# A decoder layer on one core: the order of the first two batches' keys, and batch 0's queries placed by 0/1 products

### Which function is being tuned?

```python
x = x + self_attn(layernorm(x))          # x: [16, 128, 256]; causal over the 16 positions, 16 heads of 16
x = x + cross_attn(layernorm(x), ctx)    # per batch of 16; below
x = x + ffn(layernorm(x))                # 704 hidden, gated

# cross attention of one batch: 128 features, 16 heads of 8, 256 queries and 256 keys
q = Wq @ target + bq;  k = Wk @ source + bk;  v = Wv @ source + bv
dot = einsum('bhdt,bhds->bhts', q, k) / sqrt(8)
dot = mask * dot - (1 - mask) * 1e6
out = einsum('bhts,bhds->bhdt', softmax(dot, -1) * mask, v)
```

### Which lines change?

Batch 0's queries no longer pass through DRAM: for each of its eight score steps TensorE multiplies the six terms q6[:, c, :] by 0/1 bf16 matrices (`lift`) and adds them up in a PSUM bank, and ScalarE copies 48 rows for each half of the heads into qs[0]. Their mask rows alone are loaded from DRAM. Batch 0's key projection is done in the last tile of stage 1; batch 1's split, store and load of keys move to slots -9 to -7 (the load was in slot 4); batches 1 and 2 have a buffer of their own for q's six terms (q6_next). Some of the keep_busy products go. The diff, cut: the allocation of `lift`, and on GpSimd the same switch to `k_step`, `q_due` and `q6_of` in two more places, are left out.

```diff
+def k_step(slot, offset, first):
+    return 1 if slot == first else (None if due(slot, offset) == 1 else due(slot, offset))
 def pair_at(slot, offset):
...
         k6, _ = part(small, 10 * E, [P, NT, E], BF16)
+        q6_next, _ = part(small, 13 * E, [P, NT, E], BF16)
         qs = ring("qs", [P, 8, E], BF16)
...
         res, x2 = (views(mid, (9 + 3 * i) * E, [P, E], RING) for i in range(2))
+        def q6_of(n):
+            return q6_next if n in (1, 2) else q6
...
-                n = q_due(t, -7)
+                if t == -19:
+                    for s in range(2):
+                        sp.dma_start(qs[0][64 * s + MASK_ROW:64 * s + ROWS, :, :],
+                                     q_dram[0, 8 * s:8 * s + 8, MASK_ROW:ROWS].rearrange("h r t -> r h t")
+                                     ).then_inc(sem("q_loaded0"), 16)
+                n = q_due(t, -7) or None
                 if n is not None:
                     r = n % RING
                     at_least(sp, sem("t_full"), 16 * (n - RING + 1))
-                    sp.wait_ge(sem("q_stored"), 16 * (n + 1))
+                    sp.wait_ge(sem("q_stored"), 16 * n)
                     for s in range(2):
...
-                n = due(t, -14)
+                n = k_step(t, -14, -8)
                 if n is not None:
...
-                n = 0 if t == -12 else due(t, -4) or None
-                if n is not None:
+                n = {-12: 0, -7: 1}.get(t, due(t, -4) or None)
+                if n is not None and not (n == 1 and t == 4):
                     r = n % RING
...
-                n = q_due(t, -9)
+                n = q_due(t, -9) or None
                 if n is not None:
                     sp.wait_ge(sem("q_lo_set"), n + 1)
                     sp.dma_start(q_dram[n].rearrange("h r t -> h (r t)")[:, 0:MASK_ROW * E]
                                  .rearrange("h (d c) -> h d c", d=DH2),
-                                 q6.rearrange("p n t -> p (n t)")).then_inc(sem("q_stored"), 16)
+                                 q6_of(n).rearrange("p n t -> p (n t)")).then_inc(sem("q_stored"), 16)
...
+                if y and not b:
+                    if number(y) == TILES - 1:
+                        pe.wait_ge(sem("w2_loaded"), 16 * 8)
+                        pe.wait_ge(sem("pt1_set"), 3 * TILES - 1)
+                        pe.wait_ge(sem("prob1_ready"), 4 * TILES)
+                        nc.tensor.transpose(bank[4][:, 0:2 * L], mask_rows[:], ident[0:2 * L, 0:2 * L]).then_inc(sem("mcol_full"), 1)
+                        pe.wait_ge(sem("c_loaded0"), 16)
+                        mm(bank[0][:, 0:E], wk2[:], c_in[0][:], start=True, stop=True).then_inc(sem("k_full"), 1)
                 if a:
...
                 last.then_inc(sem("pv2_done"), 1)
+            def lifted(k):
+                if k == 0:
+                    pe.wait_ge(sem("lift_set"), 2)
+                    pe.wait_ge(sem("q_lo_set"), 1)
+                at_least(pe, sem("q_placed"), k - 1)
+                for c in range(NT):
+                    last = mm(bank[4 + k % 2][:, 0:E], lift[:, k, NT - 1 - c:NT - 1 - c + P], q6[:, c, :],
+                              start=c == 0, stop=c == NT - 1)
+                last.then_inc(sem("q_lifted"), 1)
...
                     r = n % RING
+                    if n == 0:
+                        if 1 <= k < SLOTS - 1:
+                            lifted(k + 1)
+                        pe.wait_ge(sem("q_placed"), k + 1)
                     if k == 0:
...
-                if t in (2, 3, 5, 6, 7, 9):
+                if t in (7, 9):
                     keep_busy(1, 256)
...
                     last.then_inc(sem("v_full"), 1)
-                    if n == 0:
-                        keep_busy(3, 512)
...
                     gate_up(n, 0, 1)
+                if t == -8:
+                    lifted(0)
+                if t == -6:
+                    lifted(1)
...
                     mm(bank[6][:, 0:E], wq2[:], xn2[n % RING][:], start=True, stop=True).then_inc(sem("q_full"), 1)
-                m = k_due(t, -20)
+                m = k_due(t, -20) or None
                 if m is not None:
...
                     keep_busy(3, 512)
-                elif m == 2:
-                    keep_busy(1, 512)
-                elif n in (0, 1):
-                    keep_busy(4, 512)
+                elif n == 0:
+                    keep_busy(3, 512)
...
+            def q_placed(k):
+                act.wait_ge(sem("q_lifted"), k + 1)
+                for s in range(2):
+                    part = slice(64 * s, 64 * s + MASK_ROW)
+                    last = nc.scalar.copy(qs[0][part, k, :], bank[4 + k % 2][part, 0:E])
+                last.then_inc(sem("q_placed"), 1)
+            def k_middle(n):
+                act.wait_ge(sem("k_rest_set"), n + 1)
+                nc.scalar.copy(k6[:, 3:6:2, :], kr[:].unsqueeze(1).broadcast_to([P, 2, E])).then_inc(sem("k_mid_set"), 1)
             def tanh(n, group):
...
+                if t == -8:
+                    q_placed(0)
+                if t == -5:
+                    q_placed(1)
+                if 1 <= t < SLOTS - 1:
+                    q_placed(t + 1)
+                if t == -8:
+                    k_middle(1)
                 n = q_due(t, -11)
                 if n is not None:
                     act.wait_ge(sem("qf_set"), n + 1)
-                    at_least(act, sem("q_stored"), 16 * n)
-                    nc.scalar.copy(q6[:, 2:5, :], qf[:].unsqueeze(1).broadcast_to([P, 3, E])).then_inc(sem("q_hi_set"), 1)
+                    if n == 3:
+                        act.wait_ge(sem("q_lifted"), SLOTS)
+                    at_least(act, sem("q_stored"), 16 * (n - 1))
+                    nc.scalar.copy(q6_of(n)[:, 2:5, :], qf[:].unsqueeze(1).broadcast_to([P, 3, E])).then_inc(sem("q_hi_set"), 1)
                 n = q_due(t, -10)
                 if n is not None:
                     act.wait_ge(sem("q_rest_set"), n + 1)
-                    nc.scalar.copy(q6[:, 1:6:4, :], qr[:].unsqueeze(1).broadcast_to([P, 2, E])).then_inc(sem("q_mid_set"), 1)
+                    nc.scalar.copy(q6_of(n)[:, 1:6:4, :], qr[:].unsqueeze(1).broadcast_to([P, 2, E])).then_inc(sem("q_mid_set"), 1)
...
-                n = due(t, -16)
-                if n is not None:
+                n = k_step(t, -16, -9)
+                if n is not None:
+                    if n == 0:
+                        act.wait_ge(sem("pv1_done"), TILES)
                     act.wait_ge(sem("kf_set"), n + 1)
                     at_least(act, sem("k_stored"), 16 * n)
                     nc.scalar.copy(k6[:, 0:3, :], kf[:].unsqueeze(1).broadcast_to([P, 3, E])).then_inc(sem("k_hi_set"), 1)
                 n = due(t, -15)
-                if n is not None:
-                    act.wait_ge(sem("k_rest_set"), n + 1)
-                    nc.scalar.copy(k6[:, 3:6:2, :], kr[:].unsqueeze(1).broadcast_to([P, 2, E])).then_inc(sem("k_mid_set"), 1)
+                if n is not None and n != 1:
+                    k_middle(n)
...
             v.memset(w_down[TAIL:, CH - 1, :], 0.0)
+            v.memset(lift[:].bitcast(F32), 0.0)
             for r in range(RING):
...
                     turned_out(0)
+                if y and number(y) == TILES - 1:
+                    dve.wait_ge(sem("k_full"), 1)
+                    dve.wait_ge(sem("m_loaded0"), 16)
+                    v.scalar_tensor_tensor(kf[:], bank[0][:, 0:E], bk_col[:], m_in[0][:], ALU.add, ALU.mult
+                                           ).then_inc(sem("kf_set"), 1)
                 if y:
...
             dve.wait_ge(sem("ident_loaded"), 16)
+            dve.wait_ge(sem("consts_set"), 1)
+            for s in range(2):
+                v.tensor_copy(lift[:, :, NT - 1 + 64 * s:NT - 1 + 64 * s + MASK_ROW:NT],
+                              ident[:].rearrange("p (s k d) -> p s k d", s=2, k=SLOTS)[:, s]).then_inc(sem("lift_set"), 1)
             v.tensor_copy(pick.rearrange("p q (g r) -> p q g r", g=4),
...
                 n = q_due(t, -10)
-                if n is not None and n < 2:
+                if n == 0:
                     dve.wait_ge(sem("q_hi_set"), n + 1)
-                    v.tensor_tensor(qr[:], qf[:], q6[:, 2, :], ALU.subtract).then_inc(sem("q_rest_set"), 1)
+                    v.tensor_tensor(qr[:], qf[:], q6_of(n)[:, 2, :], ALU.subtract).then_inc(sem("q_rest_set"), 1)
                     dve.wait_ge(sem("q_mid_set"), n + 1)
-                    v.tensor_tensor(q6[:, 0, :], qr[:], q6[:, 1, :], ALU.subtract).then_inc(sem("q_lo_set"), 1)
+                    v.tensor_tensor(q6_of(n)[:, 0, :], qr[:], q6_of(n)[:, 1, :], ALU.subtract).then_inc(sem("q_lo_set"), 1)
...
-                n = due(t, -15)
+                n = k_step(t, -15, -9)
                 if n is not None:
...
-                n = due(t, -10)
-                if n is not None and n >= 2:
+                n = q_due(t, -10)
+                if n:
                     pool.wait_ge(sem("q_hi_set"), n + 1)
```

(13 more changed lines are left out.)

### What did one profiled run look like?

One profiled execution on the slowest core, in us unless ns is written; L12 is line 12 of the kernel. 1 busy time (PEld: TensorE's weight loads), 2 busy tenths in 40 slices (PEclk: granted clock), 3 DMA queues, 4 the chain that ended last, 5 costly groups with the idle time before them and its releaser, 6 DMA issues.

```text
span 525.2 us, 12921 instructions
## 1 busy us (share of the span) xinstructions
PE 487.3 (93%) x4787; PEld 337.5 (64%) x4787; DVE 394.9 (75%) x712; ACT 344.5 (66%) x1042; POOL 197.7 (38%) x262
## 2 busy tenths in 40 slices
PE   6899999999879478799999999999999999999897
PEld 5688888888644233366665766765666666655676
DVE  4699999998843664788788888888788888786352
ACT  1899898998923246667677667667667666566531
POOL 3678786632022222345135244244343343112010
PEclk9999999999999856999999999999999999999999
DMA  5716412111315752674574664565665564520300
GB/s 158 230 43 143 94 31 41 22 34 27 66 30 141 202 130 67 173 190 118 145 196 103 170 177 116 163 174 125 161 159 137 150 176 100 121 70 25 82 11 20
DMA packets 68094, 59.42 MB, mean 113 GB/s; under 512 B 8064, under 2 KB 62400, under 8 KB 68032
## 3 DMA queue, kind: packets, MB, share of 16 engines
q1 hardware_dynamic: 67296, 56.50, 42.0%
q0 software_dynamic: 736, 2.10, 1.9%
HBM read 31.56 MB, written 24.64 MB: 107 GB/s over the span
## 4 chain that ended last, share of the span: by engine, by line
PE 44%; DMA 11%; ACT 4%; issue 4%; DVE 3%; SPq 3%; POOL 1%; POOLq 0%; DVEq 0%; ACTq 0%
PE bank L549 12%; PE bank L529 9%; PE bank L562 7%; PE score L578 5%; DMA o_dram<-ints 4%; PE bank L603 4%; DMA small<-o_dram 3%; DMA q_dram<-small 2%; ACT wide L833 2%; PE score L549 1%; PE bank L674 1%; DMA turned<-k_dram 1%; PE bank L624 1%; PE score L562 1%; SPq L294 1%
## 5 line engine op out<-in xcount | busy, mean ns | idle before, releaser
L833 ACT ACTIVATE wide<-bank 128x512 f32<-128x512 f32 x256 | 139.1, 597 | 53.1 <-PE bank L603 51.8
L1094 DVE TENSOR_REDUCE nmax<-score 128x4 f32<-128x1024 f32 x128 | 154.1, 1216 | 13.2 <-PE score L578 12.6
L529 PE MATMUL bank<-wide,va 128*16 128x256 f32 x1024 | 67.7, 395 | 4.3 <-issue 1.2
L578 PE MATMUL score<-turned,qs 56*128 56x256 bf16 x512 | 52.2, 283 | 8.2 <-DMA turned<-k_dram 6.4
L603 PE MATMUL bank<-qs,turned 56*128 56x256 bf16 x512 | 54.0, 277 | 3.8 <-ACT wide L833 3.3
L549 PE MATMUL bank<-small,w_gate 128*128 128x128 f32 x352 | 50.4, 286 | 4.6 <-DVE mid L1034 2.9
L549 PEld LDWEIGHTS bank<-small,w_gate 128*128 128x128 f32 x352 | 42.6, 191 | 15.2 <-DVE mid L1034 6.2
L549 PE MATMUL bank<-small,w_up 128*128 128x128 f32 x352 | 47.9, 279 | 0.0
L562 PE MATMUL bank<-w_down,mid 128*128 128x256 f32 x168 | 46.4, 398 | 1.5 <-DVE mid L1034 1.4
L1031 DVE SCALAR_TENSOR_TENSOR small<-small,bank 128x256 f32<-128x256 f32 x44 | 18.2, 414 | 39.2 <-ACT small L802 39.2
L529 PEld LDWEIGHTS bank<-wide,va 128*16 128x16 f32 x1024 | 26.4, 98 | 31.6 <-issue 15.4
(11 more groups left out here) (151 smaller groups left out, 959.6 us busy)
## 6 DMA issues: line engine op xcount, KB each, us to landing
o_dram<-ints SPq DMA_DIRECT2D x15, 512.0 KB, 4.4
turned<-k_dram SPq DMA_DIRECT2D x32, 224.0 KB
qs<-q_dram SPq DMA_DIRECT2D x32, 224.0 KB
k_dram<-small SPq DMA_DIRECT2D x16, 384.0 KB, 3.7
q_dram<-small SPq DMA_DIRECT2D x16, 384.0 KB, 3.4
small<-o_dram SPq DMA_DIRECT2D x30, 128.0 KB, 2.7
wide<-in_x SPq DMA_DIRECT2D x16, 128.0 KB
x_all<-small SPq DMA_DIRECT2D x16, 128.0 KB
```

Of the source, the lines that this page charges most:

```text
L529: last = mm(bank[6][32 * g:32 * g + 2 * DH2, s * E:(s + 1) * E], va[n % RING][:, kt, 8 * s + 4 * quad + g, :], prob2[quad][:, g, s, kt * E ...
L578: last = mm(score[k % 2][:, s, tt * E:(tt + 1) * E], qs[r][rows, k, tt * P:(tt + 1) * P], ks[r][rows, k, :], start=True, stop=True)
L833: nc.scalar.activation(prob2[quad][:, k % 4, s, :], bank[4 + s][:], ACT.Exp).then_inc(sem("prob2_ready"), 1)
L1094: v.tensor_reduce(nmax2[r].rearrange("p (s k a) -> p k s a", s=2, k=SLOTS)[:, k], score[k % 2].rearrange("p s (a t) -> p s a t", a=2), AX_ ...
```

### How fast was the old version?

| What | Value |
|---|---|
| measured time | 527.95 us |
| profiled execution, its own time | 527.04 us |
| its span | 525.2 us |
| mean granted TensorE clock | 0.974 |
| busy: PE, DVE, ACT, POOL | 93%, 75%, 66%, 38% |
| row maximum of one score step (L1094, DVE), mean | 1216 ns |
| exponential of one tile (L833, ACT), mean | 597 ns |
| chain that ended last | PE 44%, DMA 11%, ACT 4%, issue 4% |
| PEclk in slices 14 to 16 of 40 | 8, 5, 6 tenths; 9 elsewhere |

### Did it help?

Change in run time: -1.5%.

The changed kernel took 521.46 us (median of 4 runs, 520.04 to 521.79) against 528.22 us for the kernel before (4 runs): a ratio of 0.9854, 95% interval 0.9813 to 0.9896. The medians differ by 6.8 us, which is 1.3%; the ratio is an estimate of its own and not the quotient of the two medians. A few executions of a kernel are slow (one of the kernel before took 608.93 us), and the ratios leave them out. The profiled execution took 521.79 us, with a span of 519.8 us.

A forecast was written before the change was run, and what follows sets the result against it. No engine was taken as the limit between stage 1 and batch 1's first score product: TensorE waits for DRAM round trips. The sum was 527.95 - 7, and 1 more for the chance of the clock: 520.0 us, range 514.5 to 524.5.

The forecast's parts named there:

- The first start: Batch 0's first score product: about 1.5 us replace 8.7 us, key load then lands near 163, saving about 6 us.
- batch 0's key load ends last: Before batch 0's first score product: its key load, moved up only about 1 us, lands last, near 163.
- Batch 0's steps: Batch 0's eight score steps: at least 8 row maxima of 1.2 us, to about 174.
- The second start: Batch 1's first product: query load ends last, near 177.5, so it starts about 7 us earlier than 184.76.
- The clock: TensorE in a 3 to 4 us gap: falls to half clock more often than not; holding returns 3 to 5 us.
- An earlier start should be kept to the end: After batch 1's first score product: engines carry sixteen batches back to back, so the earlier start should last.
- The way to slower: Before or during batch 0: fewer keep_busy products, half clock, slots 2.2 instead of 1.2 us; 8 us lost, 529 us.
- The rival that the clock explains the gain: Experiments' rival, no chance given: faster because TensorE is less long at half clock, 20.5 us instead of 27.3 in all.

The follow-up runs named there:

- keys alone: Changed kernel, but batch 0's queries are stored to DRAM and loaded back as before, with the old keep_busy products there; 520.83 us, ratio 0.992 to the kernel before.
- products alone: Changed kernel, but keys as before (batch 1's split in its old slots, load in slot 4), queries still by 0/1 products; 525.77 us, ratio 1.0002 to the kernel before.

### Why was the prediction right, and where its steps missed?

Slots 0 to 7 hold the eight score steps of batch 0, slots 8 to 15 those of batch 1; starts are counted from the last store of stage 1. "Fill" is the short keep_busy products, which compute nothing used.

Main cause. Batch 1's first score product ran 8.0 us earlier (25.64 us after that store instead of 33.67), since batch 1's keys were split, stored and loaded ahead of its queries instead of loaded in slot 4, and with that the products for batch 0's queries came to be of use. With the order of the keys alone it ran 6.6 us earlier and the kernel's ratio was 0.992 (0.9875 to 0.9966); with the products alone it ran 3.0 us earlier and the ratio was 1.0002 (0.9963 to 1.0042); with both the ratio was 0.9854 (0.9813 to 0.9896), and 0.9854 again in a repeat. The intervals of the keys alone and of both overlap, so by the times alone what the products add is not settled; in the traces it is 1.4 to 1.8 us of start. With the changed kernel's key load alone put back to slot 4 the start was 2.0 to 2.3 us later and the ratio 0.9892 (0.9828 to 0.9955), so most of what the keys give comes with the earlier split and store.

One part of the change was in all of these kernels and is not separated: the second buffer for the queries' terms. Before, ScalarE waited 5.03 us for batch 0's query store before it could split batch 1's queries:

```profile
164.32 0.83 ACT L848 CAST small<-small 128x768 bf16<-128x768 f32 x1 [5.03 <-DMA q_dram<-small]
```

In the kernels with the buffer that wait is gone, and batch 1's query load was issued 21.2 us (keys alone) and 21.8 us (products alone) after stage 1's last store, against 24.1 us before. The buffer cannot carry the gain without the keys' order, since the kernel with the products alone had it and gained nothing.

Time and range. Forecast were 520.0 us and 514.5 to 524.5; measured were 521.46 us.

The first start. The prediction put the first score product near 163, with batch 0's key load last to end. It ran at 161.84, and the key load was not last: no DMA engine moved anything between about 161 and 163, so that load had landed, and TensorE came to the score product through its own queue after the copies that ended at 160.96. The size of the products and copies was right: 1.5 us forecast, 1.6 us measured (159.36 to 160.96). The step that failed is "batch 0's key load ends last", and with it the size of the keys' move: their store was forecast about 1 us earlier and went out at 153.91 instead of 155.87, 2.0 us earlier. With the products alone, where that store stays where it was, the key load did end last and the first score product waited 1.56 us for it. The windows of the changed kernel (DMA share is the last column but one):

```profile
160.00:161.00 1.00, 1.00 (x11) 0.94 (x10) 0.34 (x1) 0.75 (x3) 0.25 (x1) 1.00 0.31 56
161.00:162.00 1.00, 1.00 (x9) 0.41 (x6) 0.15 (x2) 1.00 (x2) 0.32 (x1) 1.00 0.00 0
162.00:163.00 1.00, 0.99 (x10) 0.51 (x6) 1.00 (x2) 0.34 (x1) 0.94 (x2) 1.00 0.00 0
```

Batch 0's steps. Forecast were at least eight row maxima of 1.2 us, from 163 to about 174, so 11 us; from the first score product to the end of the last row maximum they took 14.4 us (161.84 to 176.21). The prediction left out ScalarE: each step needs a copy of 0.74 us, and the copies stood in order behind the splits of batches 1 and 2. Slots 1, 2, 3 and 7 waited 1.56, 1.21, 0.26 and 1.05 us for it; the first two:

```profile
164.56 0.39 PE L616 MATMUL score<-turned,qs 56*128 56x256 bf16 x4 [1.56 <-ACT qs L842]
...
167.45 0.39 PE L616 MATMUL score<-turned,qs 56*128 56x256 bf16 x4 [1.21 <-ACT qs L842]
```

It cost nothing to speak of here because the query load, in flight until about 175.9, ended at nearly the same time.

The second start. Forecast was 177.5, with the query load last; it ran at 175.99 and waited for that load. The terms were of the right size: 4.27 us from store to load (5.0 assumed) and about 4.1 us to land (4 assumed). The load stands behind the store, as the queue waits until that has landed: it was issued at 171.81, after a wait of 3.7 us for the store of 167.54. The Trainium skill asks for this wait in "DMA: Bandwidth & Descriptors", section "Two DMAs through the same engine are not ordered": whoever issues has to wait on the first transfer's semaphore before the dependent one. This trace agrees in that the load follows the wait; no run here left the wait out. The store itself could have gone sooner. Batch 1's query terms were ready at 164.48, but the queue stood in its wait for batch 1's key store until 165.74; with the key load put back to slot 4 the query store left 14.2 us after stage 1's last store instead of 17.2. So the early key load is part of what holds the query load, and with the queries sooner batch 0's steps, which ended at 176.21, would have been next.

The clock. Forecast was a fall to half clock in a gap of 3 to 4 us before batch 1, more likely than not, and 3 to 5 us more if it held. It fell, but there was no such gap: TensorE waited 0.44 us, had been busy for about half of each us from 173 to 176, and stood at half clock from about 182 to 195 (before: about 180 to 204). The shorter stretch gave only 0.35 us in slots 8 to 15. The size forecast for a clock that holds was right for these slots: with 12 short fill products added they ran wholly at full clock and took 14.92 us instead of 18.42. That kernel's ratio was 0.9797 (0.9746 to 0.9848), whose interval overlaps that of the changed kernel.

"An earlier start should be kept to the end." This step failed in size: of 8.4 us at batch 1 (by the turned row maxima of batch 0) the profiled pair kept 4.7; a second profile of the changed kernel kept 5.9. In the first, 2.05 us went in slots 24 to 31, of which about 1.25 us are 32 value products at half clock (3.17 against 1.92 us) and 0.94 us is a wait for the row maxima's load; 1.72 us went over batches 3 to 15, 0.66 us in the second. The same loss in slots 24 to 31 was there in the repeat of the changed kernel, with the keys alone and with the products alone (21.47, 21.75 and 21.93 us against 19.50). The median difference, 6.8 us, is larger than the profiled pair's 5.3 us, as the profiled execution of the kernel before took 527.04 us, 1.2 us under its median, and that of the changed kernel 521.79 us, 0.3 us over its own. That the time still came near the forecast is in part luck, as two misses offset each other: the start was 1.5 us better than forecast (0.7 us of it from an earlier end of stage 1), what it keeps was less.

The way to slower. It was forecast that fewer fill products could leave TensorE at half clock in batch 0's steps. With the change as made it did not happen (granted clock 1.00 from 158 to 181). With the products alone it did: the score products of slots 1 and 2 took 0.61 us instead of 0.39, ScalarE waited 3.75 us for a store, and slots 0 to 7 took 17.6 us. There the products' earlier first start (4.6 us) was mostly lost before slot 8: 3.0 us were left.

The rival that the clock explains the gain is not borne out. With the keys alone TensorE stood at half clock for 27.3 us in all, as in the kernel before, and the ratio was 0.992; the changed kernel stood so for 20.5 us, and with its key load alone put back for 13.6 us, without a better ratio (0.9892). The kernel before with more fill, wholly at full clock in slots 8 to 15 (14.71 us) and at half clock for 6.8 us in all, had a ratio of 1.0022. Its fill held slot 8 back by 2.1 us, so that number is a bound for this fill, not for the clock as such.

### What carries over to other kernels?

Look for the wait that ends last at the second iteration of a pipeline, not only at the first: with the products alone the first start moved 4.6 us and was worth nothing measurable until the second batch's keys had been split, stored and loaded earlier too. When work goes from DMA to TensorE and ScalarE, count what stands ahead of it in those engines' order: a copy of 0.74 us stood behind a wait of 3.75 us for a store. And where TensorE stands at half clock at the start of the next stretch, price that stretch at both clocks; here eight slots cost 18.8 us at half clock and 14.9 us at full.

### What did the runs show of the hardware?

Slots 8 to 15, with the same work but for a few fill products, followed the granted clock, but not evenly: 18.77 and 18.78 us at 0.50, 18.42 at 0.64, 16.71 and 17.05 at 0.69 and 0.70, 14.92 and 14.71 at 1.00. In the changed kernel the full-clock part lay in the first 5 us of the stretch, when TensorE waited for VectorE, ScalarE and the maxima's load anyway; 0.14 of mean clock gained there was worth 0.35 us.

TensorE fell to half clock without a long wait: its longest from 176 to 182 was 0.69 us. In the changed kernel it was busy for 1.04 of the 2 us from 174, 1.99 of the next 2, then 0.92 and 0.97:

```profile
174.00:176.00 2.00, 1.04 (x8) 0.43 (x10) 1.82 (x2) 1.07 (x3) 1.12 (x2) 1.00 1.09 261
176.00:178.00 2.00, 1.99 (x15) 1.15 (x15) 1.29 (x3) 1.09 (x2) 0.05 (x1) 1.00 0.87 232
178.00:180.00 2.00, 0.92 (x12) 0.42 (x12) 2.00 (x4) 0.66 (x2) 1.27 (x2) 1.00 0.39 136
180.00:182.00 2.00, 0.97 (x10) 0.40 (x8) 2.00 (x3) 1.62 (x4) 2.00 (x4) 0.96 0.27 80
182.00:184.00 2.00, 1.83 (x6) 1.04 (x7) 1.18 (x2) 1.51 (x4) 0.40 (x1) 0.50 1.15 268
```

At half clock it was busy for most of nearly every us, came back to full clock only near 195, and stood at half clock again from about 199 to 202.

A store to DRAM of 384 KB and the load that depends on it took 4.27 and about 4.1 us for batch 1's queries in the changed kernel, with other transfers in flight. The 0/1 products and the copies that replace such a pair took 1.6 us for one score step (159.36 to 160.96).
